# Running the first layer's experts inside the attention's maximum and spreading stages of a graph network

**Profiler page.** The page is one execution under the profiler, slowest core; times in us unless marked ns, Lnnn a source line. Parts: engine busy times, 40 slices in busy tenths (PEclk is TensorE's granted clock), DMA queues, the critical chain, the costliest instruction groups (busy, mean ns, idle before and its releaser), DMA issues. The chain is left out here.

```text
span 5376.1 us, 75610 instructions
## 1 busy us (share of the span) xinstructions
PE 3847.5 (72%) x19144; PEld 2852.5 (53%) x19145; DVE 2487.8 (46%) x7462; ACT 918.5 (17%) x2168; POOL 2137.0 (40%) x2227
## 2 busy tenths in 40 slices
PE   2765475565449999649989567777678999739595
PEld 0552222343323329648975256666666767539485
DVE  4378796555426664552234355655652333230101
ACT  0200000000011112003431011111113333206242
POOL 2666245777567646536100146666650000000202
PEclk7977687777555555559999777777768999869797
DMA  1100002333300020000003233333691000050112
GB/s 48 25 2 4 10 2 80 105 105 105 50 8 13 11 8 1 1 14 22 0 28 102 88 93 95 92 96 92 90 83 18 5 6 5 22 169 0 37 31 67
DMA packets 185061, 246.31 MB, mean 46 GB/s; under 512 B 74917, under 2 KB 146497, under 8 KB 184087
## 3 DMA queue, kind: packets, MB, share of 16 engines
q0 software_dynamic: 91392, 146.81, 13.9%
q1 hardware_dynamic: 93591, 98.68, 6.0%
HBM read 192.10 MB, written 53.17 MB: 46 GB/s over the span
## 5 line engine op out<-in xcount | busy, mean ns | idle before, releaser
L1523 POOL DMA_INDIRECT r_gath<-transformed,tab_c x576 | 548.3, 952 | 407.4 <-PE r_prod L1664 252.5
L1664 PE MATMUL r_prod<-r_hot,r_gath 128*128 128x125 f32 x2304 | 413.9, 343 | 194.6 <-DVE r_hot L1576 144.3
L222 POOL DMA_INDIRECT table_ka<-ka_rec,ka_addr x416 | 405.7, 975 | 341.6 <-issue 125.0
L222 POOL DMA_INDIRECT table_wc<-wc_rec,wc_addr x416 | 406.8, 978 | 334.2 <-issue 125.6
L561 PE MATMUL ag_prod<-ag_gath,ag_hot 128*125 128x256 f32 x896 | 331.7, 534 | 259.0 <-DMA ag_gath<-support,ka_tab 259.0
L506 POOL DMA_INDIRECT ag_gath<-support,ka_tab x448 | 424.4, 947 | 231.0 <-issue 136.2
L1664 PEld LDWEIGHTS r_prod<-r_hot,r_gath 128*128 128x128 f32 x2304 | 379.8, 252 | 227.9 <-DVEq L1591 123.7
L561 PEld LDWEIGHTS ag_prod<-ag_gath,ag_hot 128*125 128x125 f32 x896 | 223.3, 261 | 367.0 <-issue 175.9
L2237 POOL DMA_INDIRECT by_expert<-f_nodes,f_pos x25 | 29.5, 1180 | 954.1 <-DVE f_pos L2212 946.8
L1585 DVE TENSOR_TENSOR r_sT<-r_sT,r_prod 128x250 f32 x576 | 239.5, 416 | 360.2 <-PE r_prod L1664 166.5
L948 POOL DMA_INDIRECT bm_gath<-gat_rows,kb_tab x288 | 271.6, 943 | 128.6 <-issue 73.8
(11 more groups left out here) (551 smaller groups left out, 7437.0 us busy)
## 6 DMA issues: line engine op xcount, KB each, us to landing
transformed<-c_tr SPq DMA_DIRECT2D x75, 250.0 KB
r_gath<-transformed,tab_c POOLq DMA_INDIRECT x576, 2.8
f_wd<-in_L_ffn_Wd_dram SPq DMA_DIRECT2D x8, 1024.0 KB
ag_gath<-support,ka_tab POOLq DMA_INDIRECT x448, 2.7
table_ka<-ka_rec,ka_addr POOLq DMA_INDIRECT x416, 2.1
table_wc<-wc_rec,wc_addr POOLq DMA_INDIRECT x416, 2.1
bm_gath<-gat_rows,kb_tab POOLq DMA_INDIRECT x288, 2.4
e_w<-in_L_ffn_W_dram SPq DMA_DIRECT2D x8, 512.0 KB
```

The lines of the kernel that those rows point to most:

```text
L222: nc.gpsimd.indirect_dma_start(self.table, bass.IndirectOffsetOnAxis(ap=self.addr[:, c:c + 1], axis=0), self.rec[:, c, :], None).then_inc( ...
L1523: nc.gpsimd.indirect_dma_start(gath[:, b, t % G, :], None, source, bass.IndirectOffsetOnAxis(ap=tab[:, t, 0:1], axis=0)).then_inc(gathered ...
L1664: ins = nc.tensor.matmul(prod[g % 2][:, j, h * P:(h + 1) * P], gath[:, b, j, h * 128:(h + 1) * 128], hot[:, b, j, :], start=True, stop=True)
```

**Timings so far.**

- time, median of 3: 5378.46 us (5377.13 to 5383.42)
- profiled execution: 5377.93 us, span 5376.1 us
- PE (TensorE matmul) busy: 3847.5 us, 72%
- DVE (VectorE) busy: 2487.8 us, 46%
- POOL (GpSimd) busy: 2137.0 us, 40%
- ACT (ScalarE) busy: 918.5 us, 17%
- highest rate of the 40 equal slices: 169 GB/s
- mean granted TensorE clock: 0.768

**Computes.**

```python
a_src = (h * att_src).sum(-1)
a_dst = (h * att_dst).sum(-1)
e = leaky_relu(a_src[src] + a_dst[dst], negative_slope=0.2)
e_max = segment_max(e, dst, num_segments=M)
ee = exp(e - e_max[dst])
...
out = zeros_like(x)
for ei in range(NUM_EXPERTS):                       # 4
    g = where(topk_i == ei, w, 0.0).sum(-1)
    hh = gelu(x @ W1[ei] + b1[ei], approximate=False)   # 256 -> 512
    out = out + g[..., None] * (hh @ W2[ei] + b2[ei])   # 512 -> 256
```

**Patch.**

`experts0` is dropped. A helper, `Experts0`, computes one expert on one node tile at a time: a hidden product, a Gelu, an output product, an addition of the bias, and a store of the result to DRAM. `gat_max` does this once in each of its 72 groups (node tiles 0 to 17), `gat_spread` in its first 28 groups (tiles 18 to 24). To free PSUM, both stages give up half of their transposition buffers. In `gat_max` the penalty is no longer added by TensorE: VectorE adds it while it takes the maximum, one edge tile at a time. The weights are loaded at the start of the gating, and `experts0_sum` reads the 100 results back and sums them with the gates. The scatters are dealt 88, 152, 136 and 40 over the four stages, where they were dealt 80, 96, 128 and 112.

```diff
+class Experts0:
...
+    def begin(self, ph):
+        self.hT, self.ys = ph.sb("hT", [128, self.M, P]), ph.sb("ys", [P, 2, D])
+        self.hid, self.y = ph.ps("hid", [128, self.M, P]), ph.ps("y", [P, 512])
...
+    def hidden(self, pe, n, t, e):
+        pe.wait_ge(self.gelued, n + 1)
+        for m in range(self.M):
+            for k in range(KC):
+                ins = self.nc.tensor.matmul(self.hid[:, m, :], self.w1[:, e, k, m * 128:(m + 1) * 128],
+                                            self.xT[:, k, bass.ds(t, 1), :].rearrange("p a f -> p (a f)"),
+                                            start=(k == 0), stop=(k == KC - 1))
+        ins.then_inc(self.h_made, 1)
+    def output(self, pe, n, e):
+        pe.wait_ge(self.gelued, n + 2)
+        pe.wait_ge(self.y_kept, n + 1)
+        for m in range(self.M):
+            ins = self.nc.tensor.matmul(self.y[:, 0:D], self.hT[:, m, :], self.w2[:, e, m, :], start=(m == 0), stop=(m == self.M - 1))
+        ins.then_inc(self.y_made, 1)
+    def gelu(self, act, n, e):
+        act.wait_ge(self.h_made, n + 1)
+        act.wait_ge(self.y_made, n + 1)
+        for m in range(self.M):
+            ins = self.nc.scalar.activation(self.hT[:, m, :], self.hid[:, m, :], ACT.Gelu, bias=self.b1[:, e, m:m + 1])
+        ins.then_inc(self.gelued, 1)
+    def keep(self, dve, n, e, times):
+        dve.wait_ge(self.y_made, n + 2)
+        dve.wait_ge(self.stored[e % 2], times * 16 + 16)
+        self.nc.vector.tensor_tensor(self.ys[:, e % 2, :], self.y[:, 0:D], self.b2[:, e, :], ALU.add).then_inc(self.y_kept, 1)
...
 # gat_max
-    vt = [ph.ps(f"vt{i}", [V, G * 128]) for i in range(2)]
+    vt = ph.ps("vt", [V, G * 128])
+    ffn.begin(ph)
...
-                nc.tensor.matmul(wide[c][:, :], pick[:, c, :], vT[:, s, :], start=True, stop=False)
-                nc.tensor.matmul(wide[c][:, :], ident_b[0:P, 0:P], pen[:, s, :], start=False, stop=True).then_inc(made[c], 1)
+                nc.tensor.matmul(wide[c][:, :], pick[:, c, :], vT[:, s, :], start=True, stop=True).then_inc(made[c], 1)
...
                     head(n, s, 2)
                     head(n, s, 3)
+                    ffn.output(pe, n, g)
+                    if g + 1 < NG:
+                        ffn.hidden(pe, n + 1, r, g + 1)
+                    elif not last:
+                        ffn.hidden(pe, n + 1, r + 1, 0)
...
-                    nc.vector.tensor_reduce(best[:, s, c, :], wide[c][:, :].rearrange("p (t e) -> p t e", t=G),
-                                            AX.X, ALU.max).then_inc(freed[c], 1)
+                    for j in range(G):
+                        e = slice(j * 128, (j + 1) * 128)
+                        ins = nc.vector.tensor_tensor_reduce(junk[:, c, j, :], wide[c][:, e], pen[:, s, e], 1.0, FAR, ALU.add, ALU.max,
+                                                             best[:, s, c, j:j + 1])
+                    ins.then_inc(freed[c], 1)
...
+                ffn.keep(dve, n, g, r * 2 + g // 2)
...
 # gat_spread
-    pt = [ph.ps(f"pt{g}", [P, G, 128]) for g in range(NG)]
+    pt = [ph.ps(f"pt{g}", [P, G, 128]) for g in range(2)]
+    ffn.begin(ph)
...
+                    if busy:
+                        ffn.output(pe, r * NG + g, g)
+                        if g + 1 < NG:
+                            ffn.hidden(pe, r * NG + g + 1, r + rounds, g + 1)
...
+def experts0_sum(nc, x, gates, y_d, pool_job):
+    G = 5
...
+                for g in range(NT // G):
+                    sp.dma_start(y[:, g * G:(g + 1) * G, :, :], y_d[:, g * G:(g + 1) * G, :, :]).then_inc(loaded[g], 16)
...
+                        for t in range(g * G, (g + 1) * G):
+                            nc.vector.scalar_tensor_tensor(x[:, t, :], y[:, t, e, :], gates[:, t, e:e + 1], x[:, t, :],
+                                                           ALU.mult, ALU.add).then_inc(steps, 1)
...
-                   [lambda pool: by_rel.scatter(pool, 0, 80), lambda pool: by_rel.scatter(pool, 80, 176), lambda pool: by_rel.scatter(pool, 176, 304)])
-            experts0(nc, cn, A, x, xT, gates, lambda pool: by_rel.scatter(pool, 304, by_rel.cols))
+                   [lambda pool: by_rel.scatter(pool, 0, 88), lambda pool: by_rel.scatter(pool, 88, 240), lambda pool: by_rel.scatter(pool, 240, 376)])
+            experts0_sum(nc, x, gates, y_d, lambda pool: by_rel.scatter(pool, 376, by_rel.cols))
```

More of the change, by code:

```diff
@@ L900, in spread, with __init__, loads, store @@
     return ap.unsqueeze(axis).to_broadcast(shape)
-def gat_max(nc, ph, cn, so, source, ge, top):
+class Experts0:
+    def __init__(self, nc, A, xT, y_d, w1, w2, b1, b2):
+        self.nc, self.A, self.xT, self.y_d, self.w1, self.w2, self.b1, self.b2 = nc, A, xT, y_d, w1, w2, b1, b2
+        self.M = HID0 // 128
+    def loads(self):
+        A = self.A
+        return ([(self.w1[:, e, :, :], chunks(A["L0_ffn_W1"][e, :, :])) for e in range(N_EXP0)]
+                + [(self.w2[:, e, :, :], chunks(A["L0_ffn_W2"][e, :, :])) for e in range(N_EXP0)]
+                + [(self.b1[:, :, :], A["L0_ffn_b1"].rearrange("p (e m) -> p e m", e=N_EXP0)),
+                   (self.b2[:, :, :].rearrange("p e f -> p (e f)"), row(A["L0_ffn_b2"]))])
+    def begin(self, ph):
+        self.hT, self.ys = ph.sb("hT", [128, self.M, P]), ph.sb("ys", [P, 2, D])
+        self.hid, self.y = ph.ps("hid", [128, self.M, P]), ph.ps("y", [P, 512])
+        self.h_made, self.gelued, self.y_made, self.y_kept = (ph.sem(n) for n in ("h_made", "gelued", "y_made", "y_kept"))
+        self.stored = [ph.sem(f"stored{i}") for i in range(2)]
+    def hidden(self, pe, n, t, e):
[22 more added lines that the diff above has]
+        self.nc.vector.tensor_tensor(self.ys[:, e % 2, :], self.y[:, 0:D], self.b2[:, e, :], ALU.add).then_inc(self.y_kept, 1)
+    def store(self, sp, n, t, e):
+        sp.wait_ge(self.y_kept, n + 2)
+        sp.dma_start(self.y_d[:, bass.ds(t, 1), e, :].rearrange("p a f -> p (a f)"), self.ys[:, e % 2, :]
+                     ).then_inc(self.stored[e % 2], 16)
+    def store_all(self, sp, first, count):
+        for i in range(2):
+            sp.sem_inc(self.stored[i], 16)
+        with sp.Fori(0, count) as r:
+            for e in range(N_EXP0):
+                self.store(sp, r * N_EXP0 + e, r + first, e)
+        for i in range(2):
+            sp.wait_ge(self.stored[i], 16 * (count * N_EXP0 // 2) + 16)
@@ L906, in gat_max @@
+def gat_max(nc, ph, cn, so, source, ge, top, ffn):
     G, NG, H = 4, 4, 4
@@ L914, in gat_max @@
     mask = ph.sb("mask", [V, H + 1])
+    junk = ph.sb("junk", [P, H, G, 128], BF16)
     pen, best = ph.sb("pen", [P, 2, G * 128], BF16), ph.sb("best", [P, 2, H, G])
-    vt = [ph.ps(f"vt{i}", [V, G * 128]) for i in range(2)]
+    vt = ph.ps("vt", [V, G * 128])
+    ffn.begin(ph)
     wide = [ph.ps(f"wide{c}", [P, G * 128]) for c in range(H + 1)]
@@ L922, in gat_max @@
     gate_a, steps = ph.sem("gate_a"), ph.sem("steps")
+    gate_v = ph.sem("gate_v")
     vals_ready, turned, vT_ready, picked = ph.sem("vals_ready"), ph.sem("turned"), ph.sem("vT_ready"), ph.sem("picked")
@@ L928, in gat_max, with _ @@
     with nc.Block() as block:
+        @block.sync
+        def _(sp):
+            ffn.store_all(sp, 0, rounds)
         @block.gpsimd
@@ L954, in _, with fetch @@
                 act.sem_inc(read[g], 1)
-            act.sem_inc(vT_ready, 2)
-            with act.Fori(0, rounds) as r:
-                def fetch(g):
+            act.sem_inc(vT_ready, 1)
+            act.sem_inc(ffn.y_made, 1)
+            def fetch(r, g):
                     t = bass.ds(r * step + g * G, G)
@@ L965, in fetch, with turned_out, one_round @@
                     nc.scalar.activation(ge[:, t, :], gath[:, g, :, 0:20], ACT.Copy).then_inc(read[g], 1)
-                for g in range(NG):
[L967 to L970, removed]
+            def turned_out(r, g):
+                act.wait_ge(turned, r * NG + g + 2)
+                act.wait_ge(made[H - 1], r * NG + g + 1)
+                nc.scalar.activation(vT[:, g % 2, :], vt[:, :], ACT.Copy).then_inc(vT_ready, 1)
+            def one_round(r, last):
+                for g in range(NG):
+                    more = g + 1 < NG or not last
+                    if more:
+                        turned_out(r if g + 1 < NG else r + 1, (g + 1) % NG)
+                    ffn.gelu(act, r * NG + g, g)
+                    if g + 2 < NG or not last:
+                        fetch(r if g + 2 < NG else r + 1, (g + 2) % NG)
+            fetch(0, 0)
+            turned_out(0, 0)
+            fetch(0, 1)
+            with act.Fori(0, rounds - 1) as r:
+                one_round(r, False)
+            one_round(rounds - 1, True)
         @block.tensor
@@ L975, in _ @@
             pe.sem_inc(made[H - 1], 2)
+            pe.sem_inc(pen_ready, 1)
+            pe.sem_inc(ffn.gelued, 1)
             pe.wait_ge(picked, H + 2)
@@ L981, in turn_group @@
                 for j in range(G):
```

(106 more changed lines are left out.)

**After the run.** Faster: a run takes 1.8% less time than it did.

The changed kernel takes 5282.09 us (5279.95 to 5284.45), the kernel before 5377.8 us in the same comparison: 95.7 us faster, a ratio of 0.9821 with a 95% interval of 0.981 to 0.9833. The profiled execution has a span of 5282.7 us against 5376.1.

A forecast was written before the change was run, and what follows sets the result against it. TensorE was taken to bound the experts' stage, VectorE and TensorE closely the maximum stage with experts. 290 us saved less 252 paid (117, 115, about 20) gave about 40 us faster: 5340 us, range 5225 to 5500.

The forecast's parts named there:

- the read-back: Replacing the experts' stage: 12.8 MB at 169 GB/s is 76 us, about 85 with the end of the sum; gives back 290 us.
- 7.5 us for a group of the maximum stage: Maximum stage with experts, VectorE and TensorE close together: 540 us for the stage, 117 more than 423 for its 72 groups.
- VectorE's price: Maximum stage: four 692 ns reductions leave; sixteen sums at 0.3 to 0.35 us and one 425 ns addition come: some 7 us a group.
- TensorE's price: Maximum group: about 3.4 us of own products at the low clock; one expert adds 3.6 us at full clock, 7.1 at half.
- The 3.4 us of TensorE's own products: Maximum stage: what TensorE keeps of 5.88 us a group at the low clock without the four penalty products.
- The 375 us of the experts' stage: Experts' stage, bound by TensorE at clock 1.00: 100 products, about 3.6 us each; the change takes the stage away.
- VectorE alone at 7 us a group: Case in which VectorE alone sets the pace at a full clock: kernel near 5230 us; no separate chance given.
- a clock stuck at 0.50: Clock stays 0.50 with experts in: maximum group 10.4 us, spreading 9.2, kernel near 5600 us; slower overall given 0.39.
- 6.2 was forecast: Spreading stage: 28 groups with an expert at about 6.2 us, 44 stay at 2.1: 270 us against 155, 115 more.
- The weights and eight more scatters: Ahead of the maximum stage: 4 MB of weights at the start and eight more scatters add about 20 us.

**Why the prediction fell short.**

The forecast was 5340 us, some 38 us faster; measured were 95.7. The direction was right and the time lies in the range given, but the gain came out two and a half times as large. The stages that took the experts in were priced too high, the maximum stage by 49 us and spreading by 29; the read-back was priced 23 too low. That the time lies in the range is in part luck: without loads of ScalarE's table, which the forecast did not have, the maximum stage took 437.8 us where 540 were forecast, and the kernel 5202.17 us, below the 5225 at the lower end. The loads put 71.5 us of that error back.

**The main cause.** Some three fifths of the gain come from moving the penalty from TensorE to VectorE. Done alone in the kernel before, that made it 62.8 us faster (ratio 0.9887, 0.9871 to 0.9904): the maximum stage fell from 441.1 to 387.7 us. With the experts in it and no loads of ScalarE's table it takes 437.8 us, and with the loads, as the change has it, 509.3. So 72 expert products, which at the 377.5 us for a hundred of the old stage would be 272 us, add 50 here, and the loads add 71.5. Moving the experts, with the scatters dealt anew but the penalty left on TensorE, gave a ratio of 0.9936 (0.9919 to 0.9952), 34 us. Within these intervals the two parts add up to the measured 96.

**The step that failed: 7.5 us for a group of the maximum stage, hence 117 us more for the stage.** The forecast let VectorE and TensorE need about 7 us each, and both were too high. VectorE's price rested on 0.3 to 0.35 us for each of the sixteen sums of 128 columns. Each is recorded with 286 ns, but the next one starts 0.21 us later and the read of the result hides inside. With the experts' products left out, VectorE set the pace of this stage at 5.16 us, its additions of the experts' bias included. TensorE's price was 3.6 us for an expert at the full clock and 3.4 for the stage's own products, still at the half clock; but at the full clock these shrink as well, a head of the maximum from 668 to 387 ns. A group without a load of the table takes 5.75 us, TensorE busy for 5.51 of them and VectorE for 4.72, so that TensorE sets the pace.

VectorE had room, and taking four products off TensorE, which was the limit at the half clock, was a gain of its own; the forecast had this relief, but lost it again to VectorE's 7 us. The stage grew by 68 us and not by 117. Of these 49 us, 18 come from the stage before: 72 groups of 5.88 us are 423, but with its start and end it took 441.

Three figures of the forecast do not follow from its own rows. The 3.4 us of TensorE's own products should be 3.1: four penalty products of 0.688 us, taken from 5.88. The 375 us of the experts' stage are 3.75 us a product, with 3.5 in the stage's middle, and not 3.6. And VectorE alone at 7 us a group would have given 504 us for the stage and some 5304 for the kernel, not 5230.

**The clock.** The forecast had the experts' products raise the clock for much of the time, and named a clock stuck at 0.50 as the strongest way to a slower kernel. This step held: the clock went to 0.93 in the maximum stage and 1.00 in spreading with an expert; with the products left out it was 0.50 in both. The Trainium skill, in "TensorE: Matmul & The Clock Gate", under "What's actually happening", says that "the default state is throttled, and activity releases the throttle"; the traces agree in that the clock rose from 0.50 when the experts' products came and fell back to 0.50 when they ended. They also show a stage at 0.50 whose matmul records leave no gap, the maximum stage before, where TensorE is busy in 200 of 200 us. At the higher clock the stages' own products shrink too: a record of the small spreading product takes 252 ns where it took 357. That pays for part of the experts. In spreading a group with an expert took 5.0 us (20 in 100 us) where 6.2 was forecast, so the stage grew by 86 us and not 115.

**What the forecast did not see: ScalarE's table.** In the maximum stage a group without a load takes 5.75 us, no more than a group of the kernel before. One group in four takes about 10.2: each turn of ScalarE's loop loads a table ahead of the copy at its head and another ahead of the Gelu behind it, 1.28 us a load. TensorE waits for both, and its next product takes 3.46 us against 1.99, at a clock of 0.86 against 1.00 over the group. Later in the turn copies and Gelus alternate without a load. With ScalarE's loop written out, the kernel took 5202.17 us, by the ratios 73 us less than the change, and the stage 71.5 us less: as much as it had grown by. In spreading the same two loads in each of 7 turns held TensorE up by 0.2 us at most. "ScalarE activation tables: per-element evaluation and per-set limits", a page of the Trainium skill, says under "Table sets in the compiler and the runtime" that loads are placed per block, and under "What a function is on this engine" that one takes 1283 ns; the trace shows 1283 ns and two loads in each of 17 turns.

**The read-back.** The experts' stage was to give back 290 us and gave 267. The 12.8 MB came at about 132 GB/s, not at the 169 of the page's fastest slice; the stage takes 110.6 us, not 85. The mean busy share of the 16 DMA engines was 0.31 to 0.33 meanwhile, which is what five of them, busy all the time, would make. Whether it was five is not shown, and what holds this rate down was not tried.

**The small terms.** The weights and eight more scatters ahead of the maximum stage were to cost 20 us and cost 18. Beyond these eight scatters the new deal had no price, but it carries weight: with the old deal the kernel took 5314.35 us, by the ratios 40 more than the change, since 112 scatters at 1.26 us outlast the read-back. Without the new deal, moving the experts would by this sum (34 less 40) have earned nothing; that combination was not run.

**What to carry to other kernels.**

Before work is moved into a stage, ask which of the stage's own operations sets its pace, and price taking that one away as a gain by itself. Price a chain of VectorE operations by the distance between their starts in a timeline, not by their recorded lengths. When ScalarE gets a second kind of function inside a loop, look for table loads at each turn, and ask whether another engine waits for them: here the same two loads cost 4.2 us a turn in one stage, where TensorE waited and its clock fell, and at most 0.2 in another.

**What the hardware showed that was not expected.**

- VectorE's sums with a maximum over 125 x 128 values, one operand in PSUM, are recorded with 286 ns and follow each other at 0.21 us, the 83 ns read of the result included.
- Through the maximum stage before, TensorE's records left no gap and the granted clock was 0.50. With the experts' f32 products among them it was 0.93, and 1.00 once ScalarE's table loads were gone; in spreading it was 1.00, and 0.50 in the same loop as soon as these products ended.
- Two loads of ScalarE's table in a turn, 2.57 us together, cost 4.2 us a turn in the maximum stage, where TensorE waited for them; written out, the same copies and Gelus needed one load for the whole stage.
